# Mamba block with shared and routed feed-forward: u*D as a TensorE product with diag(D), and one gating product on VectorE

### What is the reference?

```python
# per sequence; u2: silu of the convolution, z: the other half of xn @ W_in
dt = jax.nn.softplus(jnp.einsum('blr,re->ble', dt_lo, W_dt) + b_dt)
A = -jnp.exp(A_log)
def step(h, inp):
    dt_t, B_t, C_t, u_t = inp
    dA = jnp.exp(dt_t[..., None] * A)
    h = dA * h + (dt_t * u_t)[..., None] * B_t[:, None, :]
    y_t = jnp.einsum('ben,bn->be', h, C_t)
    return (h, y_t)
_, ys = lax.scan(step, h0, xs)
y = ys.transpose(1, 0, 2) + u2 * D_param
y = y * jax.nn.silu(z)
out = jnp.einsum('ble,ed->bld', y, W_out)
return x + res_scale * out
```

### Which lines change?

TensorE multiplies diag(D) (made once by ScalarE out of the identity) with u2 and adds the product to `yacc` ahead of the last unit of each pass. VectorE ends each pass with one product of `yacc`, read from PSUM, and silu(z), written to `yg`. The tile `yd`, its semaphore and the gate steps of GpSimd and VectorE are gone; the experts' second weights have a tile of their own; the taps lie in the space of `yg`. The z projections of sequences 0 and 1 change places in the order (sequence 0 now at unit 6, sequence 1 at unit 10), so that silu(z) of sequence 0 is there at unit 8. GpSimd's first product of a unit p = 0 has one more wait, for the load of C.

```diff
 EARLY = {
-    "PE": {... 10: [("z0", 0), ("z1", 0)],
+    "PE": {... 10: [("z0", 1), ("z1", 1)],
-    "ACT": {... 5: [("tr1", 2)], ... 10: [("z", 0)],
+    "ACT": {... 5: [("tr1", 2), ("diag", 0)], ... 10: [("z", 1)],
-    "POOL": {2: [("wdt1", 0)], 13: [("gate0", 0)]}, "SP": {},
+    "POOL": {2: [("wdt1", 0)]}, "SP": {},
 FFN = {
-    "POOL": {-7: ["gate0"], 1: ["gate1"], 5: ["fac2"], 8: ["x1b"]},
+    "POOL": {5: ["fac2"], 8: ["x1b"]},
 LAST = {
-    "DVE": [("y1", 3), ("gate1", 3), ("wo", 3), ...
+    "DVE": [("y1", 3), ("wo", 3), ...
...
-            yield from ((s, c) for s in PROJ[engine].get(at, []) if c >= 1)
+            yield from ((s, 0 if c == 1 and s[0] == "z" else c) for s in PROJ[engine].get(at, []) if c >= 1)
...
+        d_diag = sb("d_diag", [128, HALF, 128])
...
-        def gate(eng, on, b, hf):
-            eng.wait_ge(yd_ok, 2 * b + hf + 1)
-            eng.wait_ge(gz_ok[b % 2], 2 * (b // 2) + hf + 1)
-            if b == 0:
-                eng.wait_ge(e2h_ok, 1)
-            if b >= 1:
-                eng.wait_ge(x1_ok, b)
-            on.tensor_tensor(out=yg[:, hf, :], in0=yd[:, hf, :], in1=gz[:, b % 2, hf], op=ALU.mult).then_inc(yg_ok, 1)
...
+                elif s == "diag":
+                    act.wait_ge(cols2_ok, 1)
+                    for hf in range(HALF):
+                        fn(d_diag[:, hf], ident[:, :], ACT.Identity, scale=d_col[:, hf:hf + 1]).then_inc(diag_ok, 1)
...
             def accumulate(g):
                 b, hf, p = parts(g)
-                if g < UNITS - 1:
-                    pe.wait_ge(hcp_ok if on_pool(g) else hc_ok, multiplied(g))
                 if g == 0:
                     pe.wait_ge(xnT_ok, 2)
                 elif p == 0:
-                    pe.wait_ge(yd_ok, 2 * b + hf)
+                    pe.wait_ge(yg_ok, 2 * b + hf)
+                if p == PAIRS - 1:
+                    pe.wait_ge(diag_ok, HALF)
+                    mm(yacc[:, :], d_diag[:, hf], u2[:, b % 2, hf], start=False, stop=False)
+                if g < UNITS - 1:
+                    pe.wait_ge(hcp_ok if on_pool(g) else hc_ok, multiplied(g))
                 for k in range(2):
...
                     dve.wait_ge(yacc_ok, PAIRS * (q + 1))
-                    if b == 0:
-                        dve.wait_ge(cols2_ok, 1)
-                    if q >= 2:
-                        dve.wait_ge(yg_ok, q - 1)
-                    v.scalar_tensor_tensor(out=yd[:, hf], in0=u2[:, b % 2, hf], scalar=d_col[:, hf:hf + 1], in1=yacc[:, :],
-                                           op0=ALU.mult, op1=ALU.add).then_inc(yd_ok, 1)
-                elif s == "gate1":
-                    gate(dve, v, b, 1)
+                    dve.wait_ge(gz_ok[b % 2], 2 * (b // 2) + hf + 1)
+                    if b >= 1:
+                        dve.wait_ge(x1_ok, b)
+                    v.tensor_tensor(out=yg[:, hf], in0=yacc[:, :], in1=gz[:, b % 2, hf], op=ALU.mult).then_inc(yg_ok, 1)
```

More of the change, by code:

```diff
@@ L54 @@
 EARLY = {
-    "PE": {0: [("dt1", 0)], 4: [("cols2", 0)], 5: [("tr1", 2)], 9: [("tr1", 3)], 10: [("z0", 0), ("z1", 0)],
+    "PE": {0: [("dt1", 0)], 4: [("cols2", 0)], 5: [("tr1", 2)], 9: [("tr1", 3)], 10: [("z0", 1), ("z1", 1)],
            11: [("bias", 0), ("hot", 8)], 14: [("hot", 12)], 50: [("hot", 12)], 54: [("hot", 8)], 57: [("hot", 4)]},
     "DVE": {0: [("tr1", 1)], 4: [("cols2", 0)], 11: [("bias", 0)]},
-    "ACT": {1: [("sp1", 0)], 4: [("xres", 0)], 5: [("tr1", 2)], 9: [("tr1", 3), ("xres", 1)], 10: [("z", 0)],
+    "ACT": {1: [("sp1", 0)], 4: [("xres", 0)], 5: [("tr1", 2), ("diag", 0)], 9: [("tr1", 3), ("xres", 1)], 10: [("z", 1)],
             13: [("xres", 2)], 14: [("xres", 3)]},
-    "POOL": {2: [("wdt1", 0)], 13: [("gate0", 0)]}, "SP": {},
+    "POOL": {2: [("wdt1", 0)]}, "SP": {},
 }
@@ L123, in order @@
             at = u - N * (c - 1)
-            yield from ((s, c) for s in PROJ[engine].get(at, []) if c >= 1)
+            yield from ((s, 0 if c == 1 and s[0] == "z" else c) for s in PROJ[engine].get(at, []) if c >= 1)
         for c in range(SEQS):
-            yield from ((s, c) for s in FFN[engine].get(u - N * (c + 1), []) if (s, c) != ("gate0", 0))
+            yield from ((s, c) for s in FFN[engine].get(u - N * (c + 1), []))
     yield from LAST[engine]
@@ L204, in build @@
         h_sb, hcp = (sb(n, [128, 2, T]) for n in ("h_sb", "hcp")) if ON_POOL else (None, None)
-        yd, yg = sb("yd", [128, HALF, T]), sb("yg", [128, HALF, T])
-        taps = yd[:, :, :].rearrange("p h t -> p (h t)").rearrange("p (e k) -> p e k", k=TAPS)
-        w_e2 = yg[:, :, :].rearrange("p h t -> p (h t)").rearrange("p (e c) -> p e c", e=EXPERTS)
+        w_e2, yg = sb("w_e2", [128, EXPERTS, 128]), sb("yg", [128, HALF, T])
+        taps = yg[:, :, :].rearrange("p h t -> p (h t)").rearrange("p (e k) -> p e k", k=TAPS)
         x1, x1b = sb("x1", [128, CH, D]), sb("x1b", [128, CH, D])
@@ L229, in build @@
         a_ok, aneg_ok, e2h_ok, bias_ok, cols_ok = (sem(n) for n in ("a_ok", "aneg_ok", "e2h_ok", "bias_ok", "cols_ok"))
-        cols2_ok, early_ok, route_ok = sem("cols2_ok"), sem("early_ok"), sem("route_ok")
+        cols2_ok, diag_ok, early_ok, route_ok = sem("cols2_ok"), sem("diag_ok"), sem("early_ok"), sem("route_ok")
         stat1_ok, mv1_ok, fac1_ok, facr_ok, stat2_ok, mv2_ok, fac2_ok, var1_ok = (
@@ L242, in build @@
             sem(n) for n in ("decay_ok", "drive0_ok", "drive_ok", "scan_ok", "hc_ok", "hcp_ok", "yacc_ok"))
-        yd_ok, yg_ok, x1_ok, x1b_ok, xn2_ok, xT_ok = (sem(n) for n in ("yd_ok", "yg_ok", "x1_ok", "x1b_ok", "xn2_ok", "xT_ok"))
+        yg_ok, x1_ok, x1b_ok, xn2_ok, xT_ok = (sem(n) for n in ("yg_ok", "x1_ok", "x1b_ok", "xn2_ok", "xT_ok"))
         hs1_ok, hs_ok, he_ok, fo_ok, res_ok = (sem(n) for n in ("hs1_ok", "hs_ok", "he_ok", "fo_ok", "res_ok"))
@@ L309, in _ @@
             sp.dma_start(w_e1[:, :, :], w1.rearrange("e c h -> c e h")).then_inc(in_w_ffn, 16)
-            sp.dma_start(w_e2, w2.rearrange("e h c -> h e c")).then_inc(in_w_ffn, 16)
+            sp.dma_start(w_e2[:, :, :], w2.rearrange("e h c -> h e c")).then_inc(in_w_ffn, 16)
             sp.dma_start(rs_col[:, :], res_scale.partition_broadcast(128)).then_inc(in_w_ffn, 16)
@@ L384, in c_multiply @@
                 pool.wait_ge(scan_ok, 2 * (g + 1))
+                if parts(g)[1] == 0:
+                    pool.wait_ge(c_in[p], 16 * (parts(g)[0] + 1))
                 if multiplied(g) > 1:
@@ L412, in _ @@
                     weigh(pool, nc.gpsimd, b, int(s[-1]))
-                elif s in ("gate0", "gate1"):
-                    gate(pool, nc.gpsimd, b, int(s[-1]))
                 elif s == "fac2":
@@ L470, in silu_u @@
                 if b >= 2:
-                    act.wait_ge(yd_ok, 2 * (b - 1))
+                    act.wait_ge(yg_ok, 2 * (b - 1))
                 fn(u2[:, b % 2, hf], m[:, :], ACT.Silu, bias=cb_col[:, hf:hf + 1]).then_inc(u2_ok, 1)
@@ L886, in _ @@
                     dve.sem_inc(freed[k], 1)
-                    v.tensor_scalar(w_e2h[:, :, :], w_e2, 0.5, None, ALU.mult).then_inc(e2h_ok, 1)
+                    v.tensor_scalar(w_e2h[:, :, :], w_e2[:, :, :], 0.5, None, ALU.mult).then_inc(e2h_ok, 1)
                 elif s == "wdt0":
```

### What does the profiler show before the change?

The page is one execution under the profiler, slowest core; times in us unless marked ns, Lnnn a source line. Parts: engine busy times, 40 slices in busy tenths (PEclk is TensorE's granted clock), DMA queues, the critical chain, the costliest instruction groups (busy, mean ns, idle before and its releaser), DMA issues.

```text
span 305.9 us, 2899 instructions
## 1 busy us (share of the span) xinstructions
PE 262.3 (86%) x824; PEld 135.6 (44%) x824; DVE 248.7 (81%) x312; ACT 187.8 (61%) x277; POOL 222.8 (73%) x132
## 2 busy tenths in 40 slices
PE   3878998976999988698999869989889587898893
PEld 3423442334563433335544424336456243466762
DVE  1948869997999988989799898997999999973410
ACT  1336776999574839985748279959442647562150
POOL 4073896979899969998879597988797998710300
PEclk9996699998799999699999978899999799999999
DMA  6826992057765000478840021696700100000101
GB/s 190 219 60 225 393 387 95 10 153 250 256 226 215 0 1 9 139 240 300 247 175 0 0 43 56 228 320 233 263 0 2 34 1 1 0 0 3 34 0 34
DMA packets 25484, 38.56 MB, mean 126 GB/s; under 512 B 1710, under 2 KB 8675, under 8 KB 25468
## 3 DMA queue, kind: packets, MB, share of 16 engines
q1 hardware_dynamic: 25088, 38.18, 38.0%
q0 software_dynamic: 96, 0.07, 0.2%
q10 hardware_dynamic: 284, 0.13, 0.1%
HBM read 37.06 MB, written 1.31 MB: 125 GB/s over the span
## 4 chain that ended last, share of the span: by engine, by line
PE 49%; DVE 27%; issue 12%; ACT 9%; DMA 1%; POOL 0%; SPq 0%; DVEq 0%; ACTq 0%
PE yacc L638 17%; DVE h L812 13%; PE bank L690 9%; DVE hc L834 5%; PE bank L742 4%; DVE h_sb L812 3%; PE bank L737 3%; ACT decay L466 2%; PE bank L723 2%; PE yacc L654 2%; PE bank L761 2%; PE bank L753 2%; DMA xin<-in_L_attn_x_dram 1%; ACT L491 1%; PE bank L697 1%
## 5 line engine op out<-in xcount | busy, mean ns | idle before, releaser
L378 POOL TENSOR_TENSOR drive<-wdt,bcbc 128x1024 f32<-128x1024 f32 x63 | 147.4, 2357 | 21.0 <-DVE h L812 13.1
L466 ACT ACTIVATE decay<-dt,a_neg 128x512 f32<-128x512 f32 x128 | 85.8, 686 | 65.1 <-DVE h_sb L812 40.1
L812 DVE TENSOR_TENSOR_SCAN h<-decay,drive 128x512 f32<-128x512 f32 x94 | 110.6, 1215 | 13.9 <-ACT decay L466 11.6
L638 PE MATMUL yacc<-hc,ident 128*128 128x512 f32 x192 | 98.9, 642 | 14.2 <-DVE hc L834 10.4
L638 PEld LDWEIGHTS yacc<-hc,ident 128*128 128x128 f32 x192 | 37.3, 208 | 60.7 <-issue 36.3
L834 DVE TENSOR_TENSOR hc<-h,bcbc 128x1024 f32<-128x1024 f32 x46 | 56.3, 1224 | 1.6
L388 POOL TENSOR_TENSOR hcp<-h_sb,bcbc 128x1024 f32<-128x1024 f32 x16 | 37.6, 2352 | 10.1 <-DVE h_sb L812 10.1
L812 DVE TENSOR_TENSOR_SCAN h_sb<-decay,drive 128x512 f32<-128x512 f32 x32 | 37.3, 1206 | 0.3 <-DVE cols L862 0.2
L690 PE MATMUL bank<-xnT,w_conv 128*128 128x512 f32 x64 | 30.6, 625 | 1.1 <-DVE w_conv L846 1.1
L638 PE MATMUL yacc<-hcp,ident 128*128 128x512 f32 x64 | 30.1, 592 | 0.0
L456 ACT ACT_TABLE_LOAD x18 | 23.1, 1283 | 1.3
(11 more groups left out here) (114 smaller groups left out, 266.1 us busy)
## 6 DMA issues: line engine op xcount, KB each, us to landing
bcbc<-bc_scratch SPq DMA_DIRECT2D x64, 512.0 KB, 5.9
xin<-in_L_attn_x_dram SPq DMA_DIRECT2D x8, 128.0 KB, 4.5
out_dram<-res SPq DMA_DIRECT2D x7, 128.0 KB, 2.5
yd<-in_L_attn_conv_w_dram SPq DMA_DIRECT2D x1, 512.0 KB, 5.0
w_e<-in_L_ffn_w_dram SPq DMA_DIRECT2D x1, 512.0 KB
yg<-in_L_ffn_w_dram SPq DMA_DIRECT2D x1, 512.0 KB
w_s<-in_L_ffn_sw_dram SPq DMA_DIRECT2D x3, 128.0 KB
w_in<-in_L_attn_W_in_dram SPq DMA_DIRECT2D x1, 256.0 KB, 3.8
```

Of the source, the lines that this page charges most:

```text
L378: nc.gpsimd.tensor_tensor(out=drive[:, g % DRIVES], in0=wdt[:, b % 2, hf].unsqueeze(1).broadcast_to([128, 2, T]), in1=bcbc[:, 2 * p:2 * p ...
L466: fn(decay[r % DECAYS][:, :], dt[:, b % 2, hf, :], ACT.Exp, scale=a_neg[:, hf, n:n + 1]).then_inc(decay_ok, 1)
L638: ins = mm(yacc[:, :], ident[:, :], product(g)[:, k], start=(p == 0 and k == 0), stop=(TURN[g] % PAIRS == PAIRS - 1 and k == 1))
L812: v.tensor_tensor_scan((h_sb if on_pool(g) else first)[:, k], decay[r % DECAYS][:, :], drive[:, g % DRIVES, k], 0.0, ALU.mult, ALU.add).th ...
```

### How long did it take before?

| | before |
|---|---|
| median of 3 runs | 308.85 us (307.68 to 309.12) |
| the profiled execution | 307.74 us, its span 305.9 us |
| mean granted TensorE clock | 0.944 of full speed |
| TensorE matmul busy (PE) | 262.3 us, 86% |
| VectorE busy (DVE) | 248.7 us, 81% |
| GpSimd busy (POOL) | 222.8 us, 73% |
| ScalarE busy (ACT) | 187.8 us, 61% |
| chain that ended last | PE 49%, DVE 27%, issue 12%, ACT 9%, DMA 1%, POOL 0% |

### Faster or slower?

The kernel now needs 1.3% more time.

| | before | after |
|---|---|---|
| median of 6 runs each | 308.0 us (307.01 to 309.12) | 311.86 us (310.86 to 312.86) |
| ratio, 95% interval | | 1.0128 (1.0101 to 1.0154) |
| the profiled execution, its span | 307.74 us, 305.9 us | 311.6 us, 309.0 us |

The change makes the kernel slower by 1.3%, 3.9 us. The page of the kernel after: its span, the busy times, the granted clock in 40 slices, and the chain by engine.

A forecast was written before the change was run, and what follows sets the result against it. TensorE was taken to pace the second half-stretch, VectorE and the scan loop the first. 0.86 + 0.5 + 0.86 + 0.6 + 0.2, less 1.0, gave about 2.0 us slower, halved to 1.0: 309.8 us, range 306.8 to 312.6.

The forecast's parts named there:

- first pass ends: End of each sequence's first pass, four in all: TensorE has slack, 0.1 to 0.2 us each for pushed work, 0.6 us summed.
- the halving: Whole sum: about 2.0 us slower cut to 1.0 us, since part of a push is absorbed in the next wait.
- second pass ends: Scan ends of the first three sequences: product costs about 0.5 us at the first, 0.86 at the second, nothing at the third.
- the tail: After the last scan: TensorE runs without a gap before the last product, so 0.86 us come in and 0.73 go out.
- Price of a product: On TensorE, one added 128x512 product per pass: 0.86 us each, eight 6.9 us.
- ScalarE's two activations: Two small activations on ScalarE, making diag(D): perhaps 0.2 us, once.
- VectorE, 1.0 us saved: On VectorE: a 0.69 us gate removed in the tail and 0.3 us from shorter steps over eight, 1.0 us in all.
- The strongest way to the other side: Scan stretches: GpSimd, 93% busy, paces drive rows; 9 us less there shortens the loop some 3 us, to 306.5 us.

### Why was the prediction wrong?

The forecast was 309.8 us, 1.0 us above the 308.85 us known then, with a range of 306.8 to 312.6 us. Measured were 311.86 us, inside the range, but 3.9 us above the 308.0 us of the kernel before: nearly four times the loss that was forecast. (A pass is the 8 units of one half of the channels; each of the four sequences has a first and a second one, and each pass end got one added product.) Two steps failed: the price of the added product at the first pass ends (0.6 us put in, 1.47 us in the traces), and the halving of the sum (1.0 us taken off for an absorption that did not come).

**The cause.** The time is lost to the added product of diag(D) and u2 on TensorE: with the product left out and all else of the change in place the kernel took 307.87 us, as long as the kernel before (ratio 0.9989), and with the product alone added to the kernel before it took 313.0 us. Between the profiled executions of the changed kernel and of the one without the product, 3.88 us apart at the last result, the loss splits so: 0.56, 0.85 and 0.32 us at the second pass ends of the first three sequences, 0.86 us in the tail, 1.42 us at one first pass end (that of the fourth sequence) at which TensorE had been running at half clock, 0.4 us of setup that differs from run to run, and 0.55 us won at a clock episode that did not come.

**Price of a product, 0.86 us of TensorE time.** Right: the trace has 0.86 us from the start of the product to the next start (153.98 to 154.84 us).

**Second pass ends, 0.5, 0.86 and 0 us.** Right for the second (0.85). The first was 0.56 us in this trace, but 0.44, 0.29 and 0 us in the traces of three other kernels with a product there, so that hit is partly luck. The third cost 0.32 us, though TensorE had idled for 1.47 us there: the idle came behind the last addition, where it waited for VectorE, and the product is ahead of that addition. It delays the pass end that VectorE waits for; VectorE waited 0.23 us more, and the idle shrank to 0.78 us. Idle time is of use only if the new work can be put into it. With products in the second passes alone the kernel took 310.1 us, 2.3 us over the one without products; the terms in its trace are 0.29, 0.85, 0.32 and 0.87 us.

**Tail (the work behind the last scan), 0.86 us in and 0.73 us out.** Right: 0.86 us in, and without the product the output projection starts 0.80 us earlier after the last addition than before.

**First pass ends, 0.1 to 0.2 us each for pushed work.** This is the first step that failed, and the term was mis-sized: I priced the slack at full clock. Three of the four ends cost nothing (0.05 us together), and one cost 1.42 us, 1.47 us in all against 0.6 us. There TensorE was granted half its clock for 6.8 us, the additions of one unit took 3.58 us and not 1.72, and it fell behind VectorE; the product then went in front of the addition that VectorE was waiting for, and VectorE idled 1.32 us. With products in the second passes only, 6.8 us at half clock cost nothing at that place, but that stretch had begun earlier in TensorE's idle time: of it 4.9 us came after TensorE's start, and in the changed kernel 6.1 us did. So the 1.42 us are the product's 0.86 us, which found no slack left, and some 0.5 us of clock that a kernel without the product might have lost too. With one product and 3.4 us at half clock the cost was 0.14 us at most. Each of the four kernels with one product in the first passes (the change, the change with diag(D) on GpSimd, the product alone on the kernel before, first passes only) lost 1.1 to 1.5 us so in its trace, once. The slack is also small: with two products in each pass the first pass ends of the second and third sequences cost 0.67 and 0.96 us, where with one they cost nothing.

**ScalarE's two activations, 0.2 us.** Mis-sized: 0.5 us. They take 0.69 us together, and ScalarE, which makes the decay rows between table loads just there, had no slack: the second scan of unit 8 waited 0.50 us for its row. With diag(D) made by GpSimd it did not wait. The Trainium skill gives in "ScalarE: Activation LUTs", What ACT_TABLE_LOAD costs, 186 ns + 0.833 ns an element and about 93 ns for a pointer operand; an estimate from it for 128 elements and one such operand is 386 ns, and the two in the trace took 385 and 402 ns.

**The halving.** The second step that failed, and the larger one, 1.0 us. From a sum of 2.0 us I took 1.0 us, "since part of a push is absorbed in the next wait". Nothing absorbed it: from unit 9 to unit 16 the changed kernel is 0.86 us behind the one before, give or take 0.01 us, and from unit 57 to unit 63 it is 3.00 to 3.01 us behind. A push of the scans on VectorE was carried to the end; only a half-clock stretch that did not come gave time back, 0.55 us.

**VectorE, 1.0 us saved.** About right: 0.80 us in the tail, and 0.47 us at the other pass ends together.

**The strongest way to the other side, a loop paced by GpSimd, 3 us faster.** It did not come: GpSimd had 8.7 us less to do, and without the product the kernel was not faster (ratio 0.9959 to 1.0019). The 93% busy that it rested on holds for the first of its two stretches (27.76 of 30 us); in the second it was 86% (25.70). Its 306.5 us does not follow either: 3 us off 309.8 us are 306.8 us.

The terms as measured add up: 0.33 (setup) + 0.53 (ScalarE) + 1.73 (second pass ends) + 1.42 + 0.05 (first pass ends) - 0.55 (clock) + 0.86 - 0.80 (tail) - 0.47 (shorter ends of passes) = 3.1 us, which is the difference of the spans, 309.0 - 305.9. The 2.1 us between the forecast's 1.0 us and these 3.1 us are 1.0 for the halving, 0.87 for the first pass ends, 0.37 for the second ones, 0.33 for ScalarE and 0.33 for the setup, less 0.27 for VectorE and 0.55 for the clock. The medians differ by 3.9 us, and so do the two profiled executions: the other 0.8 us of theirs lies outside the spans (1.8 us before, 2.6 us after), and what it is stays open.

In part open: why a half-clock stretch lasts 3.4 us in one execution and 6.8 us in another. It lasted 6.8 us before passes with a product and before passes without one, but in the two traces without any product it was 3.4 us at both places. What goes with the length is when the clock fell. At these two places of eight traces the seven stretches of 6.8 us are those in which it fell 0.7 to 1.9 us before TensorE started again; in the nine of 3.4 us it fell at most 0.5 us before that start, or up to 0.9 us behind it. With one trace of each kernel it can't be said whether the added work makes the long stretches likelier.

### What carries over to other kernels?

Moving work to another engine to save two short steps pays only if that engine has a hole at the place where the work must go in: look at whether its idle time lies ahead of the step that others wait for, or behind it. Slack of TensorE should be priced at the lower clock wherever the granted clock drops in the profile, since the work that fits at full clock is what makes it late at half. Do not discount a sum by a guess that part of a push is absorbed: where the trace names no wait that can take it up, take the sum as it stands. No run here put the product at another place of the pass, such as ahead of its first unit; whether it is free there is not shown.

### What did the runs show of the hardware?

A small copy on VectorE can stand still for as long as a GpSimd instruction runs. In the setup phase VectorE copies 9x128 elements from SBUF to SBUF while GpSimd multiplies. The rows of the kernel before, and of the one with the product in first passes only:

```profile
47.00 2.36 POOL L378 TENSOR_TENSOR drive<-wdt,bcbc 128x1024 f32<-128x1024 f32 x1
...
47.71 1.77 DVE L858 COPY route_i<-route_sb 9x128 f32<-9x128 f32 x1
```

```profile
45.66 4.70 POOL L368 TENSOR_TENSOR drive<-wdt,bcbc 128x1024 f32<-128x1024 f32 x2
...
47.88 0.25 DVE L856 COPY route_i<-route_sb 9x128 f32<-9x128 f32 x1
```

Before, the copy was issued 0.7 us into a GpSimd product and ended at 49.48 us, just after that product had (49.36 us): 1.77 us. In the other kernel it was issued at 47.88 us, shortly before the boundary of two GpSimd products (45.66 + 2.35 = 48.01 us), and took 0.25 us, to 48.13 us, just after that boundary. In the kernel without the product the copy took 1.97 us and ended at 49.43 us: that is the 1.3 us by which the other execution was ahead at unit 5, more than several of the terms looked for here. In all eight traces the copy ended 0.11 to 0.13 us after a GpSimd product did. The Trainium skill says in "SBUF — State Buffer", SBUF: two separate sides, that VectorE, in some of its instructions, and GpSimd share a pair of ports under an exclusive lock, held for the whole instruction by whichever starts first; the rows agree.

TensorE's granted clock fell to half (the 1.2 GHz level) around the same idle time of 3.93 us in every trace, but not always at the same point of it. Before 242.51 us in the changed kernel it fell 0.7 us before TensorE started again, and before 243.27 us in the kernel with second passes only 1.9 us before; half clock lasted 6.8 us in both. In the kernel with first passes only it fell 0.9 us after the start at 240.35 us, and half clock lasted 3.4 us.
